# A fused graph layer and expert feed-forward: a new split of the slot work, earlier one-hot banks and gathers, and 13 dense blocks beside 12 gathered

**Profiler page.** The page is one execution under the profiler, slowest core; times in us unless marked ns, Lnnn a source line. Parts: engine busy times, 40 slices in busy tenths (PEclk is TensorE's granted clock), DMA queues, the critical chain, the costliest instruction groups (busy, mean ns, idle before and its releaser), DMA issues.

```text
span 527.6 us, 10179 instructions
## 1 busy us (share of the span) xinstructions
PE 470.5 (89%) x3575; PEld 456.7 (87%) x3575; DVE 381.2 (72%) x1005; ACT 305.1 (58%) x842; POOL 290.3 (55%) x288
## 2 busy tenths in 40 slices
PE   4996579999999999999899999933699999999993
PEld 3784579999999999999899999932699999999993
DVE  8863937787878778777777776344455789988975
ACT  2686645766676767666766756233474545544533
POOL 6669077777667667767577665600402235533442
PEclk9998679999999999999999999985799999999998
DMA  5796066777777777767768777728994011100112
GB/s 145 214 319 207 3 197 195 238 238 233 229 200 231 231 222 223 241 196 224 200 202 235 219 232 213 226 95 263 281 242 113 1 30 30 30 21 10 30 31 68
DMA packets 43989, 89.14 MB, mean 169 GB/s; under 512 B 5828, under 2 KB 27540, under 8 KB 43936
## 3 DMA queue, kind: packets, MB, share of 16 engines
q0 software_dynamic: 15984, 50.40, 32.7%
q1 hardware_dynamic: 27952, 38.07, 24.6%
HBM read 69.19 MB, written 19.25 MB: 168 GB/s over the span
## 4 chain that ended last, share of the span: by engine, by line
PE 71%; DVE 8%; DMA 6%; ACT 5%; POOL 4%; issue 4%; SPq 1%; POOLq 0%; ACTq 0%; DVEq 0%; PEldq 0%
PE ps_d L927 20%; PE ps_adj L916 13%; PE ps_s L942 11%; PE ps_adj L1021 9%; PE ps_d L1037 7%; PE ps_s L1037 6%; PE ps_t L1021 3%; DMA raw<-table,s_idx 2%; ACT lo_hot L728 2%; DMA e_raw<-in_edge_rows_dram,at_i 1%; PE ps_t L954 1%; DMA w_raw<-in_L_ffn_W_dram 1%; DMA z_cols<-z_ring 1%; PE ps_adj L884 1%; ACT z_ring L759 1%
## 5 line engine op out<-in xcount | busy, mean ns | idle before, releaser
L605 POOL DMA_INDIRECT raw<-table,s_idx x187 | 192.7, 1031 | 95.2 <-issue 47.8
L927 PE MATMUL ps_d<-y_rows,adj 125*125 125x256 f32 x1050 | 150.3, 291 | 0.5 <-DVE adj L1182 0.5
L728 ACT ACTIVATE lo_hot<-lo_bf,d_raw 128x125 f32<-128x125 bf16 x350 | 114.8, 399 | 32.1 <-DVE lo_bf L1170 31.8
L927 PEld LDWEIGHTS ps_d<-y_rows,adj 125*125 125x125 f32 x1050 | 132.5, 189 | 0.7 <-DVE adj L1182 0.7
L916 PE MATMUL ps_adj<-pair_hot,lo_hot 128*125 128x125 f32 x700 | 97.6, 283 | 8.8 <-ACT lo_hot L728 3.0
L916 PEld LDWEIGHTS ps_adj<-pair_hot,lo_hot 128*125 128x125 f32 x700 | 89.0, 197 | 10.7 <-issue 6.9
L738 ACT CAST adj<-ps_adj 125x500 fp32r<-125x500 f32 (+1 forms) x98 | 57.4, 585 | 53.8 <-PE ps_adj L916 53.7
L942 PE MATMUL ps_s<-raw,win_wgt 128*125 128x256 f32 x561 | 84.1, 282 | 4.4 <-DMA raw<-table,s_idx 2.8
L1182 DVE TENSOR_TENSOR adj<-ps_adj,adj 125x500 fp32r<-125x500 f32 (+1 forms) x98 | 60.8, 620 | 30.2 <-ACT adj L738 29.5
L942 PEld LDWEIGHTS ps_s<-raw,win_wgt 128*125 128x125 f32 x561 | 73.6, 186 | 6.0 <-issue 5.3
L1383 DVE TENSOR_TENSOR h_l<-h_x,h_h 128x378 fp32r<-128x378 f32 (+1 forms) x72 | 50.5, 702 | 20.9 <-ACT h_x L826 20.1
(11 more groups left out here) (219 smaller groups left out, 662.1 us busy)
## 6 DMA issues: line engine op xcount, KB each, us to landing
z_cols<-z_ring SPq DMA_DIRECT2D x25, 252.0 KB, 5.1
zt<-z_cols SPq DMA_DIRECT2D x8, 756.0 KB, 15.2
table<-y_rows SPq DMA_DIRECT2D x4, 1120.0 KB
x_ring<-in_x_dram SPq DMA_DIRECT2D x25, 125.0 KB
x_rows<-x_ring SPq DMA_DIRECT2D x25, 125.0 KB
raw<-table,s_idx POOLq DMA_INDIRECT x187, 4.2
x_sb<-x_rows SPq DMA_DIRECT2D x8, 336.0 KB
out_dram<-y_out SPq DMA_DIRECT2D x8, 336.0 KB
```

What stands on the lines that cost most here:

```text
L605: pool.indirect_dma_start(out=raw[:, c % RING, :, :].rearrange("p h d -> p (h d)").bitcast(F32), out_offset=None, in_=table, in_offset=bas ...
L728: a = act.activation(lo_hot[:, u % 3, t, :], lo_bf[:, u % 3, :, t], ACT.Copy, scale=d_wgt[:, at:at + 1])
L927: mm = pe.matmul(ps_d[i % 2][0:BLK, 0:dim], adj[0:BLK, i % 2, a, b, 0:BLK], y_rows[0:BLK, b, y, :], start=(b == 0 and n == 0), stop=(b == ...
```

**Starting point.**

| What | Before |
|---|---|
| median of 3 runs | 530.65 us (529.12 to 531.75) |
| the profiled execution, and its span | 529.77 us, 527.6 us |
| busy: PE, DVE, ACT, POOL | 89%, 72%, 58%, 55% of the span |
| TensorE busy and granted clock, 40 to 60 us | 11.83 us of 20, 0.71 |
| TensorE busy and granted clock, 60 to 70 us | 5.65 us of 10, 0.73 |
| TensorE busy and granted clock, 70 to 80 us | 8.81 us of 10, 0.83 |
| TensorE busy and granted clock, 200 to 300 us | 96.86 us of 100, 1.00 |
| DMA traffic in the fourth and fifth fortieth of the span (39.6 to 52.8, 52.8 to 66.0 us) | 207 and 3 GB/s |

**Task.**

```python
def _layernorm(x, axis=-1, eps=1e-05):
    m = jnp.mean(x, axis=axis, keepdims=True)
    v = jnp.var(x, axis=axis, keepdims=True)
    return (x - m) / jnp.sqrt(v + eps)

# x (3125, 256) f32; 50000 edges sorted by dst; src, dst int32; edge_weight f32
msgs = _layernorm(x)[src] * edge_weight[:, None]
agg = jax.ops.segment_sum(msgs, dst, num_segments=3125)
x = x + agg @ gnn_weight                                  # (256, 256)
z = _layernorm(x)
# feed-forward on z: 8 experts of width 512, one routing for all rows
logits = jnp.mean(z, axis=0) @ Wr + br
# ... softmax, capacity scale, softmax; the two largest weights, softmax of them
h = jax.nn.gelu(jnp.einsum('nd,edf->enf', z, W1) + b1[:, None, :], approximate=False)
y = jnp.einsum('enf,efd->end', h, W2) + b2[:, None, :]
out = jnp.einsum('ne,end->nd', w_dense, y)
x = x + (_layer_norm(out + z) * gamma + beta)
```

**Change tried.** One dense block becomes a sparse one (13 and 12), so 204 chunks are gathered in place of 187. In placing the slots, GpSimd keeps five operations per dense group of nine, and VectorE makes d_lo and d_pair with two fused ones. The first part of the window memset moves behind the third cast of edges; GpSimd places the first dense group one cast earlier. Three one-hot banks, not two, are made by VectorE among the projections, and ScalarE sets the first there. Nine gathers are issued ahead of the flag, once the table is stored. The flag is set after the third of the seven banks, not the sixth.

```diff
-DENSE = 14
+DENSE = 13
+FLAG_STEP = 2
# place_dense on GpSimd, first part as before
-                pool.wait_ge(floored, 3 * h + 3)
-                d_five, d_first = tile_f[:, at], d_away[:, at]
-                pool.tensor_scalar(d_five, d_blk[:, at], float(TILE), None, ALU.mult).then_inc(away_set, 1)
-                pool.wait_ge(away_set, 6 * h + 5)
-                pool.tensor_tensor(d_rel[:, at], d_rel[:, at], d_five, ALU.add)
-                pool.tensor_scalar(d_first, d_blk[:, at], float(BLK), None, ALU.mult).then_inc(away_set, 1)
-                pool.wait_ge(away_set, 6 * h + 6)
-                pool.tensor_tensor(d_lo[:, at], d_raw[:, 0, at], d_first, ALU.subtract)
-                pool.tensor_tensor(d_pair[:, at], d_rel[:, at], found_t[:, at], ALU.add).then_inc(placed, 1)
+                pool.wait_ge(away_set, 5 * h + 4)
+                pool.tensor_tensor(d_rel[:, at], d_rel[:, at], found_t[:, at], ALU.add).then_inc(away_set, 1)
...
             cast_edges(2)
+            pool.memset(zeros[:, 0:ZERO_PART, :], 0.0)
             cast_edges(3)
+            place_dense(0)
             cast_edges(4)
-            place_dense(0)
...
+            def gather(c):
+                if c >= RING:
+                    pool.wait_ge(taken, c - RING + 1)
+                pool.indirect_dma_start(
...
+            pool.wait_ge(z_cleared, 1)
+            pool.wait_ge(table_in, 32 * len(parts))
+            for c in range(RING):
+                gather(c)
             pool.wait_ge(flag_set, 1)
-            pool.wait_ge(table_in, 32 * len(parts))
             flag = pool.value_load(regular[0:1, 0:1])
             with pool.If(flag > 0):
-                for c in range(chunks_all):
...
+                for c in range(RING, chunks_all):
+                    gather(c)
# ScalarE: set_lo(0) behind block 22 of the projections, then
-            for u in range(AHEAD):
+            for u in range(1, AHEAD):
                 set_lo(u)
# TensorE
-                if s == 2:
+                if s == FLAG_STEP:
# VectorE
+            def place_slots(g):
+                at = slice(groups[g][1], groups[g][1] + groups[g][2])
+                h = [h for h in range(NGR) if groups[h][0] == "dense"].index(g)
+                dve.wait_ge(away_set, 5 * h + 5)
+                dve.wait_ge(floored, 3 * h + 3)
+                dve.scalar_tensor_tensor(out=d_lo[:, at], in0=d_blk[:, at], scalar=-float(BLK), in1=d_raw[:, 0, at],
+                                         op0=ALU.mult, op1=ALU.add)
+                dve.scalar_tensor_tensor(out=d_pair[:, at], in0=d_blk[:, at], scalar=float(TILE), in1=d_rel[:, at],
+                                         op0=ALU.mult, op1=ALU.add).then_inc(placed, 1)
+                dve.wait_ge(placed, h + 1)
...
-                     20: [lambda: make_hots(0)], 23: [lambda: make_hots(1)]}
+                     16: [lambda: place_slots(0)], 19: [lambda: make_hots(0)], 20: [lambda: place_slots(2)],
+                     21: [lambda: make_hots(1)], 23: [lambda: make_hots(2)]}
...
+            place_slots(4)
             for s in range(BANKS):
-                make_hots(s + AHEAD)
-                if s == 0:
+                if s == FLAG_STEP - 1:
                     count_found()
+                if s > 0:
+                    make_hots(s + AHEAD)
...
                 lay_low(s)
-                if s == BANKS - 2:
+                if s == FLAG_STEP:
                     set_flag()
```

More of the change, by code:

```diff
@@ L305, in gnn_moe @@
         rows_set = sem("rows_set")
-        away_set, checked = sem("away_set"), sem("checked")
+        away_set, s_placed, checked = sem("away_set"), sem("s_placed"), sem("checked")
         floored = sem("floored")
@@ L506, in _ @@
             zeros = win_wgt[:, :, :, :].rearrange("p j h n -> p j (h n)").bitcast(F32)
-            pool.memset(zeros[:, 0:ZERO_PART, :], 0.0)
             segments = dst.rearrange("(h e) -> h e", e=SEARCH)
@@ L534, in place_dense @@
                 pool.tensor_tensor(d_rel[:, at], d_raw[:, 1, at], tile_f[:, at], ALU.subtract).then_inc(away_set, 1)
-                pool.wait_ge(away_set, 6 * h + 1)
+                pool.wait_ge(away_set, 5 * h + 1)
                 pool.tensor_scalar(d_away[:, at], d_rel[:, at], float(TILE // 2), None, ALU.subtract).then_inc(away_set, 1)
-                pool.wait_ge(away_set, 6 * h + 2)
+                pool.wait_ge(away_set, 5 * h + 2)
                 pool.tensor_tensor(d_away[:, at], d_away[:, at], d_away[:, at], ALU.mult).then_inc(away_set, 1)
-                pool.wait_ge(away_set, 6 * h + 3)
+                pool.wait_ge(away_set, 5 * h + 3)
                 pool.tensor_scalar(found_t[:, at], d_away[:, at], float((TILE // 2 + 1) ** 2), 1024.0, ALU.is_ge,
                                    ALU.mult).then_inc(away_set, 1)
-                pool.wait_ge(floored, 3 * h + 3)
-                d_five, d_first = tile_f[:, at], d_away[:, at]
-                pool.tensor_scalar(d_five, d_blk[:, at], float(TILE), None, ALU.mult).then_inc(away_set, 1)
-                pool.wait_ge(away_set, 6 * h + 5)
-                pool.tensor_tensor(d_rel[:, at], d_rel[:, at], d_five, ALU.add)
-                pool.tensor_scalar(d_first, d_blk[:, at], float(BLK), None, ALU.mult).then_inc(away_set, 1)
-                pool.wait_ge(away_set, 6 * h + 6)
-                pool.tensor_tensor(d_lo[:, at], d_raw[:, 0, at], d_first, ALU.subtract)
-                pool.tensor_tensor(d_pair[:, at], d_rel[:, at], found_t[:, at], ALU.add).then_inc(placed, 1)
+                pool.wait_ge(away_set, 5 * h + 4)
+                pool.tensor_tensor(d_rel[:, at], d_rel[:, at], found_t[:, at], ALU.add).then_inc(away_set, 1)
             def place_sparse(g):
@@ L557, in place_sparse @@
                 pool.tensor_tensor(s_rel[:, at], s_raw[:, 1, at], win_f[:, :, :].rearrange("p g j -> p (g j)")[:, at],
-                                   ALU.subtract).then_inc(placed, 1)
+                                   ALU.subtract).then_inc(s_placed, 1)
             def check_sparse():
@@ L565, in check_sparse @@
                 t = win_f[:, :, :]
-                pool.wait_ge(placed, NGR)
+                pool.wait_ge(s_placed, 2)
                 pool.tensor_tensor(u, rel, least_f[:, :].unsqueeze(1).to_broadcast(by_block), ALU.subtract)
@@ L596, in _ @@
             pool.memset(z_sb[96:P, :, :], 0.0).then_inc(z_cleared, 1)
+            def gather(c):
+                if c >= RING:
+                    pool.wait_ge(taken, c - RING + 1)
+                pool.indirect_dma_start(
+                    out=raw[:, c % RING, :, :].rearrange("p h d -> p (h d)").bitcast(F32), out_offset=None, in_=table,
+                    in_offset=bass.IndirectOffsetOnAxis(ap=s_idx[:, c:c + 1], axis=0),
+                ).then_inc(gathered[c % RING], 16)
+            pool.wait_ge(z_cleared, 1)
+            pool.wait_ge(table_in, 32 * len(parts))
+            for c in range(RING):
+                gather(c)
             pool.wait_ge(flag_set, 1)
-            pool.wait_ge(table_in, 32 * len(parts))
             flag = pool.value_load(regular[0:1, 0:1])
             with pool.If(flag > 0):
-                for c in range(chunks_all):
[L603 to L608, removed]
+                for c in range(RING, chunks_all):
+                    gather(c)
             with pool.Else():
+                for r in range(RING):
+                    pool.wait_ge(gathered[r], 16)
                 with pool.Fori(0, general) as c:
@@ L703, in keep_b1, with set_lo @@
                 act.copy(b1_all[:, :, :].rearrange("p e f -> p (e f)"), ps_one[:, 256:256 + experts * FB]).then_inc(b1_kept, 1)
+            def set_lo(u):
+                n = min(BANK, TILES - BANK * (u % BANKS))
+                act.wait_ge(lo_made, u + 1)
+                if u >= 3:
+                    act.wait_ge(mapped, u - 2)
+                for t in range(n):
+                    at = TILES * (u // BANKS) + BANK * (u % BANKS) + t
+                    a = act.activation(lo_hot[:, u % 3, t, :], lo_bf[:, u % 3, :, t], ACT.Copy, scale=d_wgt[:, at:at + 1])
+                a.then_inc(lo_set, 1)
             among = {2: [lambda: root_batch(1)], 7: [lambda: root_batch(2)], 11: [lambda: keep_slots(0)],
@@ L708, in _ @@
                      15: [lambda: keep_slots(2)], 16: [lambda: floor_blocks(2)],
-                     17: [lambda: root_batch(4)], 18: [lambda: keep_slots(3), lambda: high_slots(3)], 19: [keep_b1],
+                     17: [lambda: root_batch(4)], 18: [lambda: keep_slots(3), lambda: high_slots(3)], 19: [keep_b1], 22: [lambda: set_lo(0)],
                      20: [lambda: keep_slots(4)], 21: [lambda: floor_blocks(4)]}
@@ L719, in _ @@
                     part()
[L721 to L729, removed]
             def lay_bank(u):
@@ L1165, in make_hots @@
                 at = slice(TILES * i + BANK * m, TILES * i + BANK * m + n)
-                if m == 0 and i % 5 == 0:
-                    dve.wait_ge(placed, (1, 3, 5)[i // 5])
                 if u >= 3:
```

(10 more changed lines are left out.)

**After the run.** The edit saved 3.1% of the run time.

The kernel took 514.33 us (median of four executions, 511.67 to 514.46) where the one before took 530.75 us in the same comparison: a ratio of 0.9688, with an interval of 0.966 to 0.9715, 16.4 us less. The forecast was 514 us. One of the four executions of the run with the late flag took 928.86 us, and the time given for that run is the median of the other three.

What follows compares the result with a forecast made beforehand. TensorE was taken to set the pace from about 72 to 347 us, and waits for slots, flag and first gather from 44 to 72 us. 8.4 + 9.5 - 1.5 = 16.4 us less gave 514 us, 509 to 521 us in 8 of 10 cases.

Steps and rivals of the forecast that it cites:

- the start: From 44 to 72 us: TensorE enters the steps about 7 us sooner and the 2.65 us wait goes, near 9.5 us.
- slot work: Ahead of the check: GpSimd loses twelve small operations, so VectorE no longer stands still for it; no size of its own.
- the swap: TensorE's steps: one dense block (14.3 us) traded for a sparse one (6.0 us) removes about 8.4 us.
- stalls for gathers: TensorE's steps, mostly the last block, with no banks to map: 1.5 us taken back because GpSimd nearly binds.
- the 2.65 us wait for the first gather: Before TensorE's first sum of gathered rows: nine gathers issued some 14 us earlier have landed when needed, so 2.65 us go.
- GpSimd's rate: Gathers behind the flag: 195 at 1.03 us plus about 0.3 us need some 260 us against steps of about 271 us.
- The strongest way to the other side: Contention stretches gathers to 1.25 us plus 0.3 us; GpSimd sets the pace, 302 us, ending near 552 us; slower 0.02.

**Why the prediction was right, and where its reasons were not.**

**The main cause.** Two things shorten the kernel by 16.4 us, from 530.75 to 514.33 us. TensorE has one dense block less to make and one gathered block more to add up, which is worth 5.5 us (with 14 dense blocks again and all else as changed it took 519.78 us). And the start is shorter: the gathers on GpSimd begin at 49.6 us and not at 65.3 us, with the first sum of gathered rows at 62.5 us and not at 71.2 us. With slot work, flag and gathers put back together, and the swap kept, the kernel took 525.04 us; so the start is worth 10.7 us. By the ratios to the kernel before, each taken in its own comparison, the two are worth 4.7 and 11.2 us.

**The swap: right, a little large.** From the starts of instructions on TensorE it was put at 8.4 us, less 1.5 us of stalls for gathers, 6.9 us. From the first gathered sum to the end of the last the swap takes off 7.5 us, and the stalls measured 1.4 us in the last block, where they were foreseen; with 14 dense blocks there is 0.9 us of them too. In time 5.5 us remain: in the profiled executions the stretch starts 0.5 us earlier with 14 dense blocks, and the changed kernel takes 0.9 us more from the end of the steps to the end of the kernel, where nothing was changed. That leaves about 6 us there.

**The start: its size nearly right, one of its reasons wrong.** It was put at 9.5 us: 7 us of earlier entry into the steps, and the 2.65 us wait for the first gather, removed by issuing nine gathers ahead of the flag. In the traces the first dense sum starts 5.9 us earlier (66.28 us before, 60.42 us now) and the wait is gone, so the first gathered sum starts 8.7 us earlier. The step that failed is the last one: it is not the early issue alone that removes the wait. With the nine gathers behind the flag again the kernel took 514.57 us and no first gather was waited for, because the flag now comes at about 52 us and the table is stored only near 49 us. The late flag alone cost nothing either, 513.80 us, because the gathers had gone ahead of it. Each covers for the other; with both undone the kernel took 521.05 us. So a part that costs nothing when it alone is put back may still be one of two that carry the gain.

**GpSimd's rate: seen, but not seen through.** The prediction set 260 us for the 195 gathers behind the flag against 271 us of steps and took off 1.5 us. Counted from the very first, it is 203 intervals of 1.34 us, 271.7 us when nothing holds GpSimd up, as in the run with late flag and late gathers. The steps can't end before the first gather, plus 271.7 us, plus the 6.75 us from the start of the last gather to the end of the last gathered sum in that run. With the first gather at 59.9 us that gives 338.35 us, the end measured there. Two other runs test it. With the nine gathers alone behind the flag the first gather starts at 52.95 us, which gives 331.4 us; measured were 331.26 us. With slot work, flag and gathers all put back it starts at 64.09 us, which gives 342.5 us; measured were 342.09 us. With 49.6 us it gives 328.1 us, and the changed kernel ends its steps at 331.0 us. Of these 3 us GpSimd spent 2.8 us waiting for buffers that TensorE had not yet freed, all before 136 us; from there on it issues without a stop, and in the last block TensorE waits 1.4 us for it. So the two engines are all but level. With 187 gathers and the rest as changed, GpSimd had far more room: 282 us from first to last, 1.52 us each. That is the second worth of an early first gather, which the prediction didn't count: after the swap, a later first gather moves the end one for one once the 3 us are used up. It is why the start is worth 10.7 us: with its three parts put back the first gathered sum came only 7.8 us later, but the last one ended 11.1 us later.

**The exact figure was luck.** The forecast of 16.4 us less and the measured 16.4 us agree better than their parts. The profiled executions differ by 15.3 us: 8.7 us at the start where 9.5 us were forecast, 7.7 us in the steps where 6.9 us were, and about 1 us lost in the feed-forward, for which the prediction had no term.

The Trainium skill, "Perfetto Trace Analysis", section "DMA Instruction — SWDGE (GPSIMD)", says that the profiled end of such an instruction is the end of the descriptor generation, not of the transfer. The trace agrees: a gather is busy for 0.95 us in the median, and its data land 4.5 us after the issue in the median. So GpSimd's busy time is that of issuing, and whether the issuing binds is read from the row of starts on GpSimd: from 200 to 300 us GpSimd is busy 77.14 us of 100 in the changed kernel, and yet it waits for nothing but the 0.30 us between gathers.

**The slot work: right in the trace, hidden in the time.** The prediction let VectorE stand still no more because GpSimd loses operations ahead of the check. VectorE waited 7.09 us for the check before and not at all after the change; with all slot work back on GpSimd alone it waited 3.20 us, and the first dense sum started 2.3 us later. The kernel then took 515.5 us, 1.2 us more, which can't be told from none. Beside the late flag and the late gathers, slot work and the count's old place add 4.0 us by the medians (525.04 against 521.05 us), with intervals that overlap; in the traces the first gather starts 4.2 us later and the steps end 3.7 us later. These two weren't taken apart, so how much is the slot work's alone stays open.

**The strongest way to the other side** was a gather of 1.25 us under contention. It measured 1.03 us with 204 gathers as with 187, so that way didn't open.

**What to carry to other kernels.**

When work moves from one engine to another, count the second engine's whole queue from its first instruction to its last, not its rate alone: here 203 intervals of 1.34 us make 271.7 us, and the start of the first decides whether they bind. Undo parts in pairs as well as singly, since two that cover for each other both look free: 514.57 and 513.80 us alone, 521.05 us together. And a further block moved to the gathers would add 17 intervals, about 23 us by that rate, to a queue that has only 3 us of slack; that is an estimate from the runs, and it wasn't tried.

**What the runs showed of the hardware.**

The granted clock of TensorE differed from kernel to kernel in the same stretch, and this blurs gains of a few us. A start that was 2.3 us later, with all slot work on GpSimd, ended the gathered sums only 0.5 us later: the full clock (2.4 GHz) was granted from 60 to 70 us, where the changed kernel had 0.76 of it on average, and its first nine dense sums took 1.34 us against 2.28 us.

The 1 us lost behind the steps goes the same way. TensorE waits about 4 us in both kernels (4.02 and 4.10 us) and then resumes the feed-forward, at 375.8 us before and at 359.2 us after the change. These are the busy times by stretch from there, before and then after the change (columns as above):

```profile
376.00:391.00 15.00, 14.72 (x83) 14.40 (x84) 9.26 (x15) 10.70 (x20) 0.00 (x0) 0.89 1.06 241
```

```profile
359.39:374.39 15.00, 15.00 (x79) 15.00 (x80) 9.27 (x15) 10.74 (x20) 0.00 (x0) 0.81 1.06 257
```

The granted clock is 0.89 in the one and 0.81 in the other, with nothing changed in this stage. In the timelines four matmuls take 1.46 us at the half clock (1.2 GHz) and about 0.86 us at the full one; the rows on both sides of the change of pace, before and then after the change:

```profile
377.80 1.46 PE L1021 MATMUL ps_t<-zt,w_h 128*128 128x378 f32 x4
...
379.55 0.86 PE L1021 MATMUL ps_adj<-zt,w_h 128*128 128x378 f32 x4
```

```profile
363.16 1.46 PE L1023 MATMUL ps_adj<-zt,w_h 128*128 128x378 f32 x4
...
365.05 0.91 PE L1023 MATMUL ps_adj<-zt,w_h 128*128 128x378 f32 x4
```

The change of pace comes 3.7 us after the resumption before, and 5.8 us after it now. From the resumption to the end of the span it is 151.8 us before and 153.1 us now. What decides that moment, no run here shows.
